# Writing the pipelines of a six-layer decoder out in full instead of looping on the engines

### What is the reference?

```python
x = x + _L0_attn_ref(_layernorm(x), ...)      # linear attention, 8 heads
x = x + _L0_xattn_ref(_layernorm(x), ctx_1024, ctx_1024, ...)  # cross attention, 16 heads, softmax
x = x + _L0_ffn_ref(_layernorm(x), ...)       # causal attention, then 8 experts: top 2, 1120 slots each
x = x + _L1_attn_ref(_layernorm(x), ...)      # gated recurrence with ternary weights
x = x + _L1_xattn_ref(_layernorm(x), ctx_1024, ...)            # linear cross attention, 8 heads of 64
x = x + _L1_ffn_ref(_layernorm(x), ...)       # int8 projection
```

### What was edited?

The loop on the engines goes away. Every step of every pipeline, on all engines, is written out with Python integers, in the same order as before; what the steps do is not touched.

```diff
     most = max(lag for _, lag in stages)
-
-    def step(k, p):
+    for s in range(n + most):
         for fn, lag in stages:
-            q = p - lag
-            kk, pp = k + q // unroll, q % unroll
-            if isinstance(k, int) and not 0 <= unroll * kk + pp < n:
-                continue
-            fn(kk, pp)
-
-    first = -(-(most + 2) // unroll)
-    last = n // unroll
-    for s in range(unroll * min(first, last)):
-        step(s // unroll, s % unroll)
-    if last > first:
-        with eng.Fori(first, last) as k:
-            for p in range(unroll):
-                step(k, p)
-    for s in range(n, n + most):
-        step(s // unroll, s % unroll)
+            q = s - lag
+            if 0 <= q < n:
+                fn(q // unroll, q % unroll)
```

### Where does the old version spend its time?

How to read it: one execution, slowest core, us unless ns; L and a number is a source line. 1 busy time by engine, 2 the same in 40 slices (tenths; PEclk the granted TensorE clock), 3 DMA queues, 4 the chain that set the end, 5 groups by cost and what they waited for, 6 DMA issues and landing times. The chain is left out here.

```text
span 3624.3 us, 48436 instructions
## 1 busy us (share of the span) xinstructions
PE 2672.0 (74%) x15944; PEld 1901.9 (52%) x15944; DVE 2286.1 (63%) x4937; ACT 1245.6 (34%) x3247; POOL 766.2 (21%) x769
## 2 busy tenths in 40 slices
PE   5776899999976888706999992133332999999972
PEld 3554555555544555506999992122331566666651
DVE  5667788888877999830000003699987555555559
ACT  1222445455443444401222220244552333334430
POOL 2000223222223434341000005212210111111112
PEclk9998999999988989958999996555555999999995
DMA  2000000000013000051112114000001000000001
GB/s 61 1 0 18 25 23 22 24 26 22 22 41 129 19 15 18 24 157 44 55 58 82 59 56 106 25 1 1 0 0 37 21 18 17 17 17 17 17 10 41
DMA packets 117240, 121.81 MB, mean 34 GB/s; under 512 B 30620, under 2 KB 108387, under 8 KB 116116
## 3 DMA queue, kind: packets, MB, share of 16 engines
q1 hardware_dynamic: 111380, 107.74, 9.8%
q0 software_dynamic: 5760, 12.87, 1.2%
HBM read 81.86 MB, written 40.54 MB: 34 GB/s over the span
## 5 line engine op out<-in xcount | busy, mean ns | idle before, releaser
L1485 DVE COPY ex_y<-ex_ps_y 112x512 f32<-112x512 f32 x40 | 27.7, 692 | 568.3 <-PE ex_ps_y L1452 568.3
L773 PE MATMUL ca_scores<-ca_qm,ca_kT 128*125 128x448 f32 x768 | 319.4, 552 | 14.6 <-DVE ca_es L702 14.5
L1452 PE MATMUL ex_ps_y<-moe_w,ex_hT 128*112 128x256 f32 x1280 | 282.9, 379 | 0.0
L1442 PE MATMUL ex_ps_h<-ex_xT,moe_w 128*128 128x224 f32 x1280 | 251.3, 355 | 1.1 <-ACT ex_xT L1466 1.1
L1452 PEld LDWEIGHTS ex_ps_y<-moe_w,ex_hT 128*112 128x112 f32 x1280 | 223.3, 177 | 46.8
L1442 PEld LDWEIGHTS ex_ps_h<-ex_xT,moe_w 128*128 128x128 f32 x1280 | 244.2, 192 | 4.5 <-ACT ex_xT L1466 1.5
L1882 PE MATMUL gr_ps_q<-ident_bf,gr_qb 112*128 112x112 bf16 x64 | 8.9, 294 | 301.4 <-DVE gr_qb L1781 301.4
L699 DVE TENSOR_REDUCE ca_mx<-ca_scores 125x8 f32<-125x896 f32 x192 | 208.0, 1083 | 32.7 <-PE ca_scores L773 31.2
L1474 ACT ACTIVATE ex_hT<-ex_ps_h 128x448 f32<-128x448 f32 x160 | 87.1, 544 | 408.2 <-PE ex_ps_h L1442 408.2
L773 PEld LDWEIGHTS ca_scores<-ca_qm,ca_kT 128*125 128x125 f32 x768 | 136.8, 188 | 147.2 <-issue 138.1
L702 DVE TENSOR_TENSOR ca_es<-ca_scores,ca_mx 125x896 f32<-125x896 f32 x192 | 209.5, 1091 | 6.6
(11 more groups left out here) (433 smaller groups left out, 6277.8 us busy)
## 6 DMA issues: line engine op xcount, KB each, us to landing
moe_w<-L_ffn_moe_w SPq DMA_DIRECT2D x16, 1024.0 KB
ca_ct<-ctx SPq DMA_DIRECT2D x32, 375.0 KB
lc_ct<-ctx SPq DMA_DIRECT2D x32, 375.0 KB
expert_in<-ma_zeros SPq DMA_DIRECT2D x7, 1280.0 KB
ex_xr<-expert_in SPq DMA_DIRECT2D x40, 224.0 KB
expert_out<-ex_y SPq DMA_DIRECT2D x40, 224.0 KB
rows_a_x<-x SPq DMA_DIRECT2D x8, 448.0 KB
x<-rows_a_x SPq DMA_DIRECT2D x32, 112.0 KB
```

The costliest lines, as they stand in the source:

```text
L773: last = nc.tensor.matmul(ps_s[0:TN, 2 * i + h, 0:W4], kT[:, p, i, t * TN:(t + 1) * TN], qm[:, p, i, 4 * h:4 * h + 4].rearrange("p h n -> ...
L1442: last = nc.tensor.matmul(ps_h[h][:, j * R2:(j + 1) * R2], w1s[:, p // PER, i, f * P:(f + 1) * P], xT[:, p % 2, i], start=i == 0, stop=i = ...
L1452: last = nc.tensor.matmul(ps_y[p % 2][0:S, b * D:(b + 1) * D], hT[:, p % 2, f, b * S:(b + 1) * S], w2s[:, p // PER, f], start=f == 0, stop ...
```

### How long did it take before?

| what | value |
|---|---|
| median of three runs | 3613.85 us |
| span of the profiled execution | 3624.3 us |
| instructions | 48436 |
| PE (matmul) busy | 2672.0 us, 74% |
| DVE (VectorE) busy | 2286.1 us, 63% |
| ACT (ScalarE) busy | 1245.6 us, 34% |
| POOL (GpSimd) busy | 766.2 us, 21% |
| 400 to 1050 us (cross attention) | PE 622.87 of 650 us, DVE 572.65 us |
| 1700 to 2250 us (experts) | PE 496.79 of 550 us, DVE 49.69 us |

### What was predicted before the run?

Each stage was taken as bounded by its own busiest engine. Attention -6, other stages -2 and code-loading stalls +2 summed to -6 us, giving 3608 us, with a range from 3594 to 3628 us.

### What happened to the run time?

About level: a run takes 0.4% less time than it did.

Written out, the kernel takes 3599.28 us (median of five runs, 3596.55 to 3602.63) against 3613.85 us: a ratio of 0.996, with an interval from 0.9947 to 0.9972, or 10 to 19 us less. It is faster by 0.4%.

What follows compares the result with a forecast made beforehand.

Steps and rivals of the forecast that it cites:

- The sparse stage's attention: VectorE sets the pace; looping items take 15.32 us, written-out ones 15.01; writing out twenty items saves about 6 us.
- The experts: TensorE sets the pace; 13.35 us an item written out or looping, so the loop costs nothing there.
- The other stages: Loops expected to hide where TensorE or a full VectorE leads; estimated gain another 2 us in all.
- Code loading: Instruction queues, all stages: code grows by roughly two to three times; about 2 us allowed for stalls.
- feared 25 us: Strongest opposing case, experts: code loads queue behind 1 MB weight loads; about ten TensorE stalls of 2.5 us, giving 3633 us.

### Why the prediction held, and which of its terms were mis-sized

The kernel went from 3613.85 to 3599.28 us. The main cause is that register work and loop turns left the engines on the path: 6.0 us in the sparse stage's attention, 3.1 us in cross attention and 1.5 us in linear attention, 10.6 us in all. The two comparisons of the kernels gave 14.6 us (10 to 19) and 9.9 us (6 to 15), and with the first stage's clock held full by extra matmuls in both kernels the difference was 16 us; so of these up to 6 us are not traced to a stage.

**The sparse stage's attention: right, in size too.** The prediction read two forms of one code in the trace of before: items written out at 15.01 us, the looping ones at 15.32 us, and so 20 x 0.3 = 6 us. The twenty items fell from 306.39 to 300.40 us. That VectorE, which sets the pace, carries it was also right: with its program alone written out they took 300.57 us, with the four others alone 305.98 us.

**The experts: right.** The step was that a loop costs nothing where TensorE leads, because items took 13.35 us either way. They still do: thirty items took 400.54 us before and 400.45 us after.

**The other stages: right that something is left there, wrong in who sets the pace, and too small.** The prediction put 2 us on all of them, a third of the attention's term, which it read from no row, and took it that loops hide behind a busy TensorE or VectorE. Cross attention alone gave 3.1 us (21.52 and 21.60 us an item became 21.44 us), linear attention 1.5 us (274.0 to 272.5 us with the clock held full). In cross attention TensorE is busy for 96% of the time and yet its loop does not decide: with it alone written out no item got shorter, nor with VectorE's alone, and with the loops of the four engines beside TensorE written out all of them did. A busy share did not say whose register work lies on the path. TensorE hands its products to ScalarE and waits for the copies; ScalarE in its loop began one of them 0.08 us later in every item and another 0.07 us later in every second item, which is the whole 3.1 us. The trace before held a hint: of the three periods of that stage that were written out with the pipeline full, two took 21.45 and 21.44 us, the third 21.54 us.

**Code loading: wrong by its 2 us.** The prediction allowed that much for stalls, and feared 25 us. Instructions moved grew from 1.20 to 2.92 MB, between the experts' first and last copy from 0.19 to 0.37 MB, and no item of the experts, beside whose 1 MB weight loads they travel, took longer. The Trainium skill, "Runtime: NRT & Kernel Launch", section "Instruction fetch mechanics", says that streaming past a block of code is mostly hidden, which these items agree with. It also says that a taken branch to code that is not at hand stalls the engine. No run here shows a long stall of that kind: the loop's 42 branches took 0.24 us at most on TensorE and 0.07 us on VectorE, where some 0.2 us more passed before the next instruction; whether that is fetching was not tested.

**What the sum left out** is the first stage's clock. In two profiles that stage differed by 9.3 us (291.6 against 282.3 us) and looked like the largest gain; in a second pair it went the other way (285.9 against 287.7 us), and with that stage alone written out it took 288.8 us. It depends on whether a stretch of half clock falls into an item after TensorE's waits, which neither kernel settles. The Trainium skill, "TensorE: Matmul & The Clock Gate", section "HAM oscillation — how this bites in real kernels", describes a clock that falls anew with each tile's wait; the trace agrees that it falls after a wait (granted clock 0.50 after one of 1.93 us, 1.00 when the wait was filled), but here it falls in some items only. With those waits filled by matmuls whose results nobody reads, the stage took 272.5 us and the written-out kernel 3588.34 us, the fastest version here.

So the sum of -6 - 2 + 2 = -6 us should have been about -6 - 5 + 0 = -11 us. The direction held. That the time fell within the range says less, since the range was 34 us wide: 3608 us was 9 us too high, 5 us by the two terms above and the rest by what is not traced.

### What carries over to other kernels?

Where a pipeline writes its first items out and then loops, compare the two periods in its own trace: the difference times the looping items is what writing it out is worth, and the stage here whose periods agreed, the experts, gained nothing. Look for the register work on every engine of the chain of hand-overs and not only on the busiest one. Before a difference between two profiles is believed, take a second profile of each: a stage that depends on the granted clock can move by more than the change does.

### What did the runs show of the hardware that was not expected?

In the sparse stage's attention VectorE takes up to 1.82 us for operations on one element per partition that take 0.16 us elsewhere, in the kernel before as in the changed one. The timeline of VectorE before, and of GpSimd in the same stretch:

```profile
1282.97 0.77 DVE L100 SCALAR_TENSOR_TENSOR ma_n_t<-ma_n_rs 128x1 f32<-128x1 f32 x1
1283.78 1.82 DVE L101 TENSOR_TENSOR ma_n_t<-ma_n_t,ma_n_ve 128x1 f32<-128x1 f32 x1
...
1285.83 0.16 DVE L100 SCALAR_TENSOR_TENSOR ma_n_t<-ma_n_rs 128x1 f32<-128x1 f32 x1
```

```profile
1281.84 3.75 POOL L1227 TENSOR_TENSOR ma_en<-ma_es,ma_rs 128x1024 f32<-128x1024 f32 x2
```

They are slow while GpSimd works on its two large products: the second ends at 1283.78 + 1.82 = 1285.60 us and GpSimd's work at 1281.84 + 3.75 = 1285.59 us. Operations of VectorE with one input just before, within the same products, keep their 0.15 us. The Trainium skill, "SBUF — State Buffer", section "SBUF: two separate sides", tells of a pair of ports that VectorE and GpSimd lock against each other; the rows agree. The two take 0.77 + 1.82 - 2 x 0.16 = 2.27 us more in this item than they do elsewhere. That is an estimate of some 60 us over 28 items, and an upper bound of what could be gained; moving those products was not tried.
